# Second batch's key-value similarity, output bias, and the pieces of a layer norm between softmax clips: a decoder layer on one Trainium2 core

## The chip, the cores and the metric

The kernel runs on one NeuronCore of a Trainium2 chip. The metric is the device time of one execution in microseconds (us), the median of the runs shown. The rows come from one further execution taken by the hardware profiler.

## The reference

Inputs are `x` (2 batches x 256 tokens x 256 features), a context (2 x 512 x 256) with a mask of its tokens, and the weights. Three stages follow each other, each with a residual and a layer norm over the features. What matters here:

```
Xn = layernorm(X, gamma, beta); Q, K, V = split(Xn @ W_in + b_in)
K, V = rotary(K), rotary(V)
A = sum over tokens of K/|K| * V/|V|          # one number per feature and batch
A = 0.5 * A + 0.5
x = layernorm(x + (A * Q) @ W_out + b_out + x)
ctx = softmax(mask(clip(q k^T / 4, -50, 50))) v    # 16 heads of 16, over 512 context tokens
delta = layernorm(ctx @ Wo^T + bo) ...              # scaled, beside a residual
x = layernorm(x + cross attention's result)
x = layernorm(x + down(silu(gate(x) * s) * up(x) * s) * s)
```

## The kernel before

Each engine has a program of its own, written out by hand, and they meet only in semaphores. Both batches pass through all three stages; the work of batch 1 in the first stage lies between the softmax steps of batch 0, and the second layer norm of batch 0 between the softmax steps of batch 1.

The middle of the kernel is a loop over 2 batches and 16 steps s (STEPS). A step is four heads against 128 context tokens. TensorE makes scores in pairs of steps (`scores`, L1053), ScalarE takes the exponential of 128x1024 scores (L504, "exp" below), VectorE clips it in place (L762, "clip"), and TensorE multiplies it by the values (`weigh`, L1066) into the bank `pv`. `weights` has four places, so exp of step s waits for weigh of s-4. The scores of batch 0 have two pairs of PSUM banks, those of batch 1 three, so scores of a pair of steps wait for an exp two or three steps earlier. TensorE's order is `unit(u)` for u = 0 to 15: scores of the next two steps, then weigh of two earlier steps, then side work from `side_jobs(b, w)`: for batch 0 the first-stage products of batch 1 (`aq`, `a`, `k`, `y`, `v`, `x1t`, `q`), for batch 1 the output projection of batch 0 (`delta`, w = 1) and the transposes of its normed result (`x2t`, w = 6). `begin` waits for the last users of the banks that a job takes, by the list `plan()`.

VectorE's order is the loop at L757: after the clip of a given step stand side jobs by number (`if b == 0 and s == 3`). An instruction whose result the next one needs goes through `link`, which waits for it.

Similarity (`similarity(b)`, L991 to L999): VectorE has made `kv_prod`, K*V for two tiles of 128 tokens, and GpSimd `pair_inv`, 1/(|K||V|) by token. TensorE sums over tokens with kv_prod as the stationary side and a column of pair_inv as the moving side: two feature halves by two token tiles, four products, each two instructions in the trace. The result goes to `gate_rows(b)`, which scales the weight for `y_proj(b)`. In batch 0 it is ahead of the loop, in batch 1 it is the side job of unit 1, and the first product of batch 1's keys, `k_proj(1, 0)`, is behind it.

Output projection (`out_proj(b)`, L1072): for each of two token tiles two products of one row of ones by the high and the low part of the bias `bo` (L1079), then the two products with `wo_sb` (L1083). The tile t = 0 waits ahead of its L1083 for `turn_heads` of VectorE (L732). `output_bias` (ScalarE, L459) and `bo_low` (VectorE, L685, after the clip of step 12) make the two parts.

Second layer norm of batch 0, after the clips of batch 1: delta_moments (L566, L569, L571) at s = 6, delta_centre (L739) at 7, stream2_sum (L748) at 8, stream2_moments (L566 to L571) at 9, stream2_normalise (L578) at 11, and turn_pv(1, 0) (L720), which frees bank 6, at 12. GpSimd makes the inverse roots (L369, L315) between. The transposes x2t of batch 0 go to bank 6; ScalarE takes them with x2_high(0) (L465) after the exp of step 15, and VectorE with x2_low(0) (L821) after the clip of step 15. Then comes the feed-forward part; in its midst TensorE does out_proj(1), whose result passes through the second layer norm of batch 1 (L566 to L571, L739, L748, L578) into the transposes x2t of batch 1.

Of the kernel before, what the change touches and what calls it, by code (L numbers as in the profile page):

```python
# [7 lines left out]
ALU = mybir.AluOpType  # L8
# [6 lines left out]
P = 128  # L15
# [31 lines left out]

C_GAMMA, C_BETA, C_BIN, C_BQ, C_BK, C_GS, C_US, C_RS, C_HALF = 0, 2, 4, 6, 8, 10, 16, 22, 23
NCOL = 25

# [18 lines left out]
def side_jobs(b, w):  # L69

    if b == 0:
        return {0: [(("aq", 1), 7)], 1: [(("a", 1), 4), (("k", 1, 0), 5)], 2: [(("y", 1), 7)],
                3: [(("k", 1, 1), 5)], 4: [(("v", 1, 0), 4), (("x1t", 1), 6)],
                5: [(("q", 1, 0), 5), (("q", 1, 1), 4)], 6: [(("v", 1, 1), 6)]}.get(w, [])
    return {1: [(("delta", 0), 7)], 6: [(("x2t", 0), 6)]}.get(w, [])

# [45 lines left out]
def decoder_layer(nc, x, ctx_t, mask_cols, cols, rows, rope_cos, rope_sin, w_in, w_out,  # L122
                  wq_t, wk_t, wv_t, wo_t, gate_t, up_t, down_t, out):
    with ExitStack() as stack:  # L124
        def sb(name, shape, dt=F32):
            return stack.enter_context(nc.sbuf_tensor(name, shape, dt))
        def sem(name):
            return stack.enter_context(nc.semaphore(name))
# [31 lines left out]
        w_gated = sb("w_gated", [P, DC, D])  # L160
        one_row = sb("one_row", [1, P], F32R)
        bo_hl = [sb(f"bo_{n}", [1, D], F32R) for n in HIGH_LOW]
        v_sb = sb("v_sb", [P, B * KT, NH, 32])
# [53 lines left out]
        w_gated_ready = sem("w_gated_ready")  # L217
        one_row_ready = sem("one_row_ready")
        bo_high_ready, bo_low_ready = sem("bo_high_ready"), sem("bo_low_ready")
        residual_ready = sem("residual_ready")  # L220
# [11 lines left out]
        tail_silu = sem("tail_silu")  # L232
        hidden_high_ready, hidden_low_ready = sem("hidden_high_ready"), sem("hidden_low_ready")
        last_stats, last_mean = sem("last_stats"), sem("last_mean")
        final_ready = sem("final_ready")
# [7 lines left out]
        def bank(*job):  # L243
            return PLAN.at[job][0][0]
# [53 lines left out]
        def _(pool):  # L298
# [9 lines left out]
            nc.gpsimd.memset(v_sb[:, :, :, HD:], 1.0 + PROB_EPS).then_inc(v_ones, 1)  # L308
            nc.gpsimd.memset(one_row[:].bitcast(F32), 1.0).then_inc(one_row_ready, 1)
            pool.wait_ge(const_ready, 1)  # L310
# [80 lines left out]
        def _(act):  # L391
# [65 lines left out]
            def output_bias():  # L457
                act.wait_ge(loaded["late_row"], 16)
                nc.scalar.activation(bo_hl[0][:], row[0:1, R_BO:R_BO + D], ACT.Copy).then_inc(bo_high_ready, 1)  # L459

# [96 lines left out]
        def _(dve):  # L557
            steps = [0]
            def link(ins):
                steps[0] += 1  # L560
                ins.then_inc(dve_step, 1)
                dve.wait_ge(dve_step, steps[0])
# [113 lines left out]
            def scale_down(n):  # L676
# [5 lines left out]
                last.then_inc(down_scaled, 1)  # L682
            def bo_low():
                dve.wait_ge(bo_high_ready, 1)
                nc.vector.tensor_tensor(bo_hl[1][:], row[0:1, R_BO:R_BO + D], bo_hl[0][:],  # L685
                                        ALU.subtract).then_inc(bo_low_ready, 1)

# [56 lines left out]
            def stream2_sum(b):  # L744
                dve.wait_ge(rstd_ready, root_of[b])
                dve.wait_ge(x1b_ready[b], 16)
                for t in range(TT):
                    last = nc.vector.scalar_tensor_tensor(out=delta[:, t, :], in0=delta[:, t, :],  # L748
                                                          scalar=rstd_rs[:, b, t:t + 1], in1=x1b[:, TT * b + t],
                                                          op0=ALU.mult, op1=ALU.add)  # L750
                link(last)
            def stream2_moments(b):
                moments(b, lambda t: delta[:, t, :])
# [3 lines left out]
            for b in range(B):  # L757
                for s in range(STEPS):
# [9 lines left out]
                    if b == 0 and s == 2:  # L768
                        split_q_high(0, 1)
                        split_q_low(0, 1)  # L770
                    if b == 0 and s == 3:
                        scale_down(0)
                    if b == 0 and s == 5:
# [15 lines left out]
                    if b == 0 and s == 12:  # L789
                        turn_heads(0, 0)  # L790
                        bo_low()
                    if b == 0 and s == 13:
# [11 lines left out]
                    if b == 1 and s == 3:  # L804
                        turn_heads(0, 1)
                    if b == 1 and s == 6:
                        delta_moments(0)
                    if b == 1 and s == 7:
                        delta_centre(0)
                    if b == 1 and s == 8:  # L810
                        stream2_sum(0)
                    if b == 1 and s == 9:
                        stream2_moments(0)
                    if b == 1 and s == 11:
                        stream2_normalise(0)
                    if b == 1 and s == 12:
                        turn_pv(1, 0)

# [29 lines left out]
            def output(b):  # L848
# [8 lines left out]
                normalise(b, lambda t: delta[:, t, :], lambda t: final[:, TT * b + t, :], final_ready)  # L857
            x2_low(0)
            normalise_heads(1, 0)
            turn_heads(1, 0)  # L860
# [42 lines left out]
        def _(pe):  # L903
# [87 lines left out]
            def similarity(b):  # L991
                begin("a", b)
                pe.wait_ge(prod_ready[b], 2)
                pe.wait_ge(pair_ready[b], 1)
                for c in range(DC):
                    for t in range(TT):
                        last = nc.tensor.matmul(ps[:, bank("a", b), c:c + 1], kv_prod[:, b, t, P * c:P * (c + 1)],
                                                pair_inv[:, b, t:t + 1], start=(t == 0), stop=(t == TT - 1))
                last.then_inc(*full("a", b))  # L999
# [72 lines left out]
            def out_proj(b):  # L1072
                begin("delta", b)
                pe.wait_ge(one_row_ready, 1)
                pe.wait_ge(bo_low_ready, 1)
# [139 lines left out]
```

## Time and profile before

| what | us |
|---|---|
| median of 3 runs | 123.81 |
| lowest, highest | 123.31, 124.46 |
| profiled execution, its own time | 124.14 |
| span of its trace (first to last instruction) | 121.9 |
| between the two | 2.24 |
| mean granted TensorE clock | 0.975 |

The span is shorter than the execution's time by what lies around it. Start times in rows are from the span's start; "x8" counts instructions that one row merges, and a figure in brackets is the idle time of the engine ahead of the row and what ended it. TensorE's matmul spans overlap, so a later row's start, not the sum of durations, says how long a piece took.

### The profile page before, as it was taken

To read this page: it belongs to the slowest core of one execution; us is meant where nothing else is said; L and a number is where in the kernel's file an instruction comes from. 1 tells how busy PE (TensorE), PEld (TensorE's weight loads), DVE (VectorE), ACT (ScalarE), POOL (GpSimd) and SP (SyncE) were. 2 spreads that over 40 slices of the span, in tenths; PEclk is the share of its full clock that TensorE was granted. 3 is DMA by queue.
4 is the path that set the end of the run, shared out by engine and by line. 5 is a ranking of instruction groups with operands and counts; after the bars stand their busy time and mean duration, and the time that the engine had idled before them with its cause. 6 is when DMAs were issued, how large, how long until landed. Compare 5 with 4: busy or idle time off the path is not lost. (4 is left out here: it accounts for less than half of the span.)

```text
span 121.9 us, 2264 instructions
## 1 busy us (share of the span) xinstructions
PE 106.0 (87%) x856; PEld 73.4 (60%) x856; DVE 85.4 (70%) x209; ACT 70.5 (58%) x105; POOL 30.3 (25%) x44
## 2 busy tenths in 40 slices
PE   4968999899899999899989998699999908999930
PEld 4832666466467565655736534236979908999830
DVE  0536988875699997978889269999508394636562
ACT  4012569887999888678899099875343121235200
POOL 7303833740680303400200003300041520200011
PEclk9999999999999999999999999999999997699995
DMA  2899999999229580130085000000000000020002
GB/s 80 284 307 363 377 412 375 291 225 173 50 46 210 104 166 2 22 64 5 0 161 102 0 0 0 0 5 0 3 5 0 0 0 0 0 86 0 5 0 86
DMA packets 7882, 12.22 MB, mean 100 GB/s; under 512 B 832, under 2 KB 5184, under 8 KB 7872
## 3 DMA queue, kind: packets, MB, share of 16 engines
q1 hardware_dynamic: 6304, 8.26, 19.9%
q0 software_dynamic: 1280, 3.80, 16.5%
q8 instruction: 7, 0.11, 0.4%
q10 hardware_dynamic: 288, 0.02, 0.2%
q14 instruction: 3, 0.02, 0.1%
HBM read 7.75 MB, written 0.52 MB: 68 GB/s over the span
## 5 line engine op out<-in xcount | busy, mean ns | idle before, releaser
L504 ACT ACTIVATE weights<-ps,mask_bias 128x1024 f32<-128x1024 f32 x32 | 33.9, 1112 | 6.5 <-PE ps L1053 6.0
L762 DVE TENSOR_SCALAR weights<-weights 128x1024 f32<-128x1024 f32 x32 | 21.6, 684 | 7.8 <-ACT weights L504 7.7
L1066 PE MATMUL ps<-weights,v_sb 128*32 128x256 f32 x256 | 18.0, 387 | 1.4 <-DVE weights L762 1.4
L1066 PEld LDWEIGHTS ps<-weights,v_sb 128*32 128x32 f32 x256 | 6.1, 108 | 11.2 <-DVE weights L762 4.9
L315 POOL TENSOR_TENSOR rstd<-var_eps,power 128x2 f32<-128x2 f32 x7 | 5.9, 842 | 19.2 <-DVE var_eps L571 19.2
L474 ACT ACTIVATE hidden_high<-silu 128x512 fp32r<-128x512 f32 x6 | 3.8, 631 | 10.9 <-DVE silu L834 6.4
L1053 PE MATMUL ps<-q_high,k_high 32*128 32x512 f32 x64 | 8.1, 491 | 1.6 <-ACT weights L504 1.4
L541 ACT ACTIVATE silu<-ps,col 128x256 f32<-128x256 f32 (+1 forms) x12 | 5.0, 467 | 7.7 <-PE ps L935 7.6
L972 PE MATMUL ps<-w_in_sb,z_t 128*128 128x512 f32 x16 | 7.4, 597 | 0.7 <-DVE z_t L582 0.7
L1053 PEld LDWEIGHTS ps<-q_high,k_high 32*128 32x128 f32 x64 | 3.2, 181 | 7.8 <-issue 7.6
L935 PE MATMUL ps<-x_high,gate_high 128*128 128x256 f32 x24 | 7.3, 305 | 0.2 <-issue 0.2
L935 PE MATMUL ps<-x_low,gate_high 128*128 128x256 f32 x24 | 7.2, 298 | 0.0
L935 PE MATMUL ps<-x_high,gate_low 128*128 128x256 f32 x24 | 7.1, 297 | 0.0
L1053 PE MATMUL ps<-q_low,k_high 32*128 32x512 f32 x64 | 6.7, 392 | 0.0
L1053 PE MATMUL ps<-q_high,k_low 32*128 32x512 f32 x64 | 6.6, 390 | 0.0
L325 POOL TENSOR_TENSOR crossed<-kv,sin 128x128 f32<-128x128 f32 x8 | 4.9, 631 | 6.6 <-DVE kv L609 6.6
L935 PE MATMUL ps<-down_high,hidden_high 128*128 128x256 f32 x20 | 6.1, 303 | 0.2 <-DVE hidden_high L843 0.2
L376 POOL TENSOR_TENSOR hidden_low<-silu,hidden_high 128x512 fp32r<-128x512 f32 x2 | 2.6, 1276 | 13.8 <-ACT hidden_high L474 13.8
L1014 PE MATMUL ps<-ident 128*128 128x128 f32 x20 | 4.5, 424 | 1.6 <-POOL ident L306 1.6
L424 ACT ACTIVATE squares<-kv 128x256 bf16<-128x256 f32 x8 | 3.3, 409 | 4.4 <-DVE kv L609 4.4
L935 PE MATMUL ps<-x_high,up_high 128*128 128x256 f32 x20 | 5.8, 290 | 0.0
L935 PE MATMUL ps<-down_low,hidden_high 128*128 128x256 f32 x20 | 5.8, 288 | 0.0
(149 smaller groups left out, 262.6 us busy)
## 6 DMA issues: line engine op xcount, KB each, us to landing
ctx_sb<-ctx_t SPq DMA_DIRECT2D x2, 512.0 KB, 7.6
gate_sb<-gate_t SPq DMA_DIRECT2D x1, 768.0 KB, 10.1
down_sb<-down_t SPq DMA_DIRECT2D x1, 768.0 KB, 13.8
gate_low<-gate_sb POOLq DMA_DIRECT2D x1, 768.0 KB, 5.8
down_low<-down_sb POOLq DMA_DIRECT2D x1, 768.0 KB, 5.8
row<-rows SPq DMA_DIRECT2D x1, 640.0 KB, 8.6
up_sb<-up_t SPq DMA_DIRECT2D x1, 640.0 KB, 11.3
up_low<-up_sb POOLq DMA_DIRECT2D x1, 640.0 KB, 6.2
```

The lines of the kernel that those rows point to most:

```text
L315: nc.gpsimd.tensor_tensor(rstd[:, b, :], var_eps[:, b, :], power[:, 0:TT], ALU.pow).then_inc(rstd_ready, 1)
L325: last = nc.gpsimd.tensor_tensor(crossed[:, t, :, odd::2], kv[:, t, :, 1 - odd:ROT:2], sin[:, t, odd::2].unsqueeze(1).to_broadcast([P, 2, ...
L424: nc.scalar.activation(squares[:, t, n, :], kv[:, t, n, :], ACT.Square, accum_out=norm_sq[:, b, t, n:n + 1]).then_inc(norms_ready[b], 1)
L474: nc.scalar.activation(hidden_hl[0][:, 2 * m:2 * m + 2], silu[:, n % 2], ACT.Copy).then_inc(hidden_high_ready, 1)
L504: nc.scalar.activation(weights[:, (e - 1) % NE], ps[:, k0:k0 + 2, :].rearrange("p a (h s) -> p (a h) s", h=2), ACT.Exp, scale=SCORE_SCALE, ...
L541: last = nc.scalar.activation(silu[rows, n % 2, i, :], ps[rows, bank("gate", b, m), S * i:S * (i + 1)], ACT.Silu, scale=col[rows, C_GS + f ...
L762: nc.vector.tensor_scalar(w, w, E_HIGH, E_LOW, ALU.min, ALU.max).then_inc(clipped, 1)
L935: last = nc.tensor.matmul(dst, stationary(u, i), moving(w, i), start=(first and n == 0), stop=(end and n == len(terms) - 1))
L972: last = nc.tensor.matmul(ps[:, bank("kv", b, t), :], z_t[:, i, P * n:P * (n + 1)], w_in_sb[:, i, D:3 * D], start=(i == 0), stop=(i == DC ...
L1014: nc.tensor.transpose(ps[:, 7, 0:P], ident[:], ident[:])
L1053: ins = nc.tensor.matmul(ps[:, bank("scores", b, s) + r % 2, :].rearrange("p (h s) -> p h s", h=2), k_hl[u][rows, c, keys], q_hl[v][rows, ...
L1066: last = nc.tensor.matmul(ps[32 * j:32 * (j + 1), bank("pv", b, c), S * half:S * (half + 1)], v_sb[:, b * KT + kt, (2 * c + half) * HG + j ...
```

## The change

Three edits and a change of places.

- Similarity of batch 1: VectorE now scales both tiles of kv_prod by pair_inv and adds them (`weighted_products(1)`, two linked instructions over 128x256, after the clip of step 3; `scale_down(0)` moves from there to step 4). TensorE then needs two products with a column of ones, in place of four, and waits for `prod_summed`. GpSimd sets one more small constant.
- Output bias: both parts of bo stand in two partitions of one tile, made by `split_bo` (two instructions over 2x256 in place of one over 1x256, after the clip of step 12), so that each token tile takes one product over two rows in place of two over one row. Two columns are added to `cols` for it.
- Second layer norm of batch 0: delta_moments moves from s = 6 to 5, delta_centre from 7 to 6, stream2_sum from 8 to 7; the statistics of the two tiles are apart (s = 8 and 9, the aggregates and variance at 9), and the two normalise instructions at s = 10 and 11. turn_pv(1, 0) moves behind x2_low(0), and x2t of batch 0 from bank 6 to bank 2.

```diff
-    return {1: [(("delta", 0), 7)], 6: [(("x2t", 0), 6)]}.get(w, [])
+    return {1: [(("delta", 0), 7)], 6: [(("x2t", 0), 2)]}.get(w, [])
...
+            nc.gpsimd.memset(one_rows[:].bitcast(F32), 1.0)
+            nc.gpsimd.memset(ones_col[:], 1.0).then_inc(ones_ready, 1)
...
-            def bo_low():
+            def split_bo():
                 dve.wait_ge(bo_high_ready, 1)
...
+                link(nc.vector.tensor_scalar(bo_masked[:], row[0:2, R_BO:R_BO + D], col[0:2, C_PART:C_PART + 1], None,
+                                             ALU.mult))
+                nc.vector.scalar_tensor_tensor(out=bo_parts[:], in0=bo_high[:], scalar=col[0:2, C_PART + 1:C_PART + 2],
+                                               in1=bo_masked[:], op0=ALU.mult, op1=ALU.add).then_inc(bo_parts_ready, 1)
+            def weighted_products(b):
+                dve.wait_ge(prod_ready[b], 2)
+                dve.wait_ge(pair_ready[b], 1)
+                link(nc.vector.tensor_scalar(kv_prod[:, b, 1, :], kv_prod[:, b, 1, :], pair_inv[:, b, 1:2], None,
+                                             ALU.mult))
+                nc.vector.scalar_tensor_tensor(out=kv_prod[:, b, 0, :], in0=kv_prod[:, b, 0, :],
+                                               scalar=pair_inv[:, b, 0:1], in1=kv_prod[:, b, 1, :], op0=ALU.mult,
+                                               op1=ALU.add).then_inc(prod_summed, 1)
...
+            def stream2_stats(b, t):
+                nc.vector.bn_stats(stats[:, b, t, :], delta[:, t, :]).then_inc(stats_taken, 1)
+            def stream2_variance(b):
+                dve.wait_ge(stats_taken, TT)
+                for t in range(TT):
+                    last = nc.vector.bn_aggr(mean_var[:, b, t, :], stats[:, b, t, :])
+                link(last)
+                nc.vector.tensor_scalar(var_eps[:, b, :], mean_var[:, b, :, 1], 1.0, EPS,
+                                        ALU.mult, ALU.add).then_inc(var_ready, 1)
...
                     if b == 0 and s == 3:
+                        weighted_products(1)
+                    if b == 0 and s == 4:
                         scale_down(0)
...
+                    if b == 1 and s == 5:
+                        delta_moments(0)
                     if b == 1 and s == 6:
-                        delta_moments(0)
+                        delta_centre(0)
                     if b == 1 and s == 7:
-                        delta_centre(0)
+                        stream2_sum(0)
                     if b == 1 and s == 8:
-                        stream2_sum(0)
+                        stream2_stats(0, 0)
                     if b == 1 and s == 9:
-                        stream2_moments(0)
-                    if b == 1 and s == 11:
-                        stream2_normalise(0)
-                    if b == 1 and s == 12:
-                        turn_pv(1, 0)
+                        stream2_stats(0, 1)
+                        stream2_variance(0)
+                    if b == 1 and 10 <= s < 10 + TT:
+                        normalise(0, lambda t: delta[:, t, :], lambda t: x2[:, t, :], x2_ready[0], tiles=[s - 10])
...
             x2_low(0)
+            turn_pv(1, 0)
             normalise_heads(1, 0)
...
+                if b > 0:
+                    pe.wait_ge(ones_ready, 1)
+                    pe.wait_ge(prod_summed, 1)
                 for c in range(DC):
+                    if b > 0:
+                        last = nc.tensor.matmul(ps[:, bank("a", b), c:c + 1], kv_prod[:, b, 0, P * c:P * (c + 1)],
+                                                ones_col[:], start=True, stop=True)
+                        continue
...
-                    for n in range(2):
-                        nc.tensor.matmul(out_tile, one_row[:], bo_hl[n][:], start=(n == 0), stop=False)
+                    nc.tensor.matmul(out_tile, one_rows[:], bo_parts[:], start=True, stop=False)
```

## Rows read from the trace of the kernel before

**Rows 1.** The page: busy time of each engine, share of the span, instructions.

```profile
PE 106.0 (87%) x856; PEld 73.4 (60%) x856; DVE 85.4 (70%) x209; ACT 70.5 (58%) x105; POOL 30.3 (25%) x44
```

**Rows 2.** TensorE's longest wait: who for whom, us in total, times, longest.

```profile
PE ps L928 <- DVE x2b L578: 3.5, 1, 3.5
```

**Rows 3.** Timeline of TensorE around the similarity of batch 1.

```profile
37.66 1.05 PE L997 MATMUL ps<-pair_inv,kv_prod 128*128 128x1 f32 x8
38.57 0.48 PE L935 MATMUL ps<-ctx_high,wk_high 128*128 128x512 f32 x1
```

**Rows 4.** Timeline of VectorE over the same stretch; clip 3 and what follows it.

```profile
38.28 0.69 DVE L762 TENSOR_SCALAR weights<-weights 128x1024 f32<-128x1024 f32 x1
38.88 1.27 DVE L679 SCALAR_TENSOR_TENSOR down_sb<-down_sb,col,row 128x256 f32<-128x256 f32 x3
```

**Rows 5.** Timeline of TensorE: the wait for bank 6 in batch 0.

```profile
51.48 0.66 PE L928 MATMUL ps<-ident,x 128*128 128x128 f32 x4 [0.33 <-DVE pv_turned L720]
```

**Rows 6.** Timeline of VectorE: low part of bo, and its next idle time.

```profile
55.20 0.37 DVE L685 TENSOR_TENSOR bo_low<-row,bo_high 1x256 fp32r<-1x256 f32 x1
...
58.25 0.69 DVE L762 TENSOR_SCALAR weights<-weights 128x1024 f32<-128x1024 f32 x1 [0.64 <-ACT weights L504]
```

**Rows 7.** Timeline of TensorE: output projection of batch 0, products of tile 0 and of tile 1.

```profile
66.35 1.13 PE L1083 MATMUL ps<-wo_sb,ctx_out_t 128*128 128x256 f32 x4
67.41 0.38 PE L1079 MATMUL ps<-bo_high,one_row 1*128 1x256 f32 x1
67.63 0.28 PE L1079 MATMUL ps<-bo_low,one_row 1*128 1x256 f32 x1
67.84 1.13 PE L1083 MATMUL ps<-wo_sb,ctx_out_t 128*128 128x256 f32 x4
```

**Rows 8.** Timeline of VectorE: heads turned, and the clips around the norm's pieces.

```profile
65.86 0.44 DVE L732 STREAM_TRANSPOSE ctx_out_t<-heads_turned 128x256 f32<-128x256 f32 x1
...
71.05 0.69 DVE L762 TENSOR_SCALAR weights<-weights 128x1024 f32<-128x1024 f32 x1 [3.26 <-ACT weights L504]
71.66 0.76 DVE L566 BATCH_NORM_STATS2 stats<-ps 128x6 f32<-128x256 f32 x2
...
74.99 0.88 DVE L748 SCALAR_TENSOR_TENSOR turned<-turned,rstd_rs,x_sb 128x256 f32<-128x256 f32 x2
...
77.65 1.29 DVE L762 TENSOR_SCALAR weights<-weights 128x1024 f32<-128x1024 f32 x2
79.01 0.73 DVE L578 TENSOR_SCALAR x2b<-turned,mean_var,rstd 128x256 f32<-128x256 f32 x2
```

**Rows 9.** Timeline of ScalarE: the exps of batch 1 from step 6, and x2_high(0).

```profile
69.91 6.60 ACT L504 ACTIVATE weights<-ps,mask_bias 128x1024 f32<-128x1024 f32 x6 [2.84 <-PE ps L1053]
76.80 2.13 ACT L504 ACTIVATE weights<-ps,mask_bias 128x1024 f32<-128x1024 f32 x2 [0.29 <-PE ps L1053]
79.97 2.12 ACT L504 ACTIVATE weights<-ps,mask_bias 128x1024 f32<-128x1024 f32 x2 [1.04 <-PE ps L1053]
81.97 0.60 ACT L465 ACTIVATE x_high<-ps 128x512 fp32r<-128x512 f32 x1
```

**Rows 10.** Timeline of TensorE: scores and weighs of batch 1, and the first gate product.

```profile
71.12 0.50 PE L1053 MATMUL ps<-q_high,k_high 32*128 32x512 f32 x4 [0.25 <-issue]
...
73.38 0.50 PE L1053 MATMUL ps<-q_high,k_high 32*128 32x512 f32 x4 [0.29 <-ACT weights L504]
...
78.39 0.64 PE L1066 MATMUL ps<-weights,v_sb 128*32 128x256 f32 x8 [1.06 <-DVE weights L762]
78.96 0.51 PE L1053 MATMUL ps<-q_high,k_high 32*128 32x512 f32 x4
...
83.67 0.36 PE L935 MATMUL ps<-x_high,gate_high 128*128 128x256 f32 x1 [0.16 <-issue]
```

**Rows 11.** Windows: us, busy of PE, PEld, DVE, ACT, POOL, granted clock, DMA.

```profile
40.10:62.00 21.90, 21.20 (x224) 13.13 (x227) 19.56 (x47) 18.18 (x23) 4.40 (x4) 1.00 0.26 50
102.00:105.30 3.30, 3.30 (x18) 3.30 (x17) 2.60 (x8) 0.36 (x1) 0.00 (x0) 0.51 0.00 0
```

More of the change, by code:

```diff
@@ L46 @@
 HL_PAIRS = ((0, 0), (0, 1), (1, 0))
-C_GAMMA, C_BETA, C_BIN, C_BQ, C_BK, C_GS, C_US, C_RS, C_HALF = 0, 2, 4, 6, 8, 10, 16, 22, 23
-NCOL = 25
+C_GAMMA, C_BETA, C_BIN, C_BQ, C_BK, C_GS, C_US, C_RS, C_HALF, C_PART = 0, 2, 4, 6, 8, 10, 16, 22, 23, 25
+NCOL = 27
 R_BKV, R_BOUT, R_BV, R_BO, R_LG, R_LB, R_DS = 0, 512, 768, 1024, 1280, 1536, 1792
@@ L160, in decoder_layer @@
         w_gated = sb("w_gated", [P, DC, D])
-        one_row = sb("one_row", [1, P], F32R)
-        bo_hl = [sb(f"bo_{n}", [1, D], F32R) for n in HIGH_LOW]
+        one_rows = sb("one_rows", [2, P], F32R)
+        bo_high, bo_parts = (sb(name, [2, D], F32R) for name in ("bo_high", "bo_parts"))
+        bo_masked = sb("bo_masked", [2, D])
+        ones_col = sb("ones_col", [P, 1])
         v_sb = sb("v_sb", [P, B * KT, NH, 32])
@@ L217, in decoder_layer @@
         w_gated_ready = sem("w_gated_ready")
-        one_row_ready = sem("one_row_ready")
-        bo_high_ready, bo_low_ready = sem("bo_high_ready"), sem("bo_low_ready")
+        ones_ready = sem("ones_ready")
+        bo_high_ready, bo_parts_ready = sem("bo_high_ready"), sem("bo_parts_ready")
+        prod_summed = sem("prod_summed")
         residual_ready = sem("residual_ready")
@@ L233, in decoder_layer @@
         hidden_high_ready, hidden_low_ready = sem("hidden_high_ready"), sem("hidden_low_ready")
+        stats_taken = sem("stats_taken")
         last_stats, last_mean = sem("last_stats"), sem("last_mean")
@@ L308, in _ @@
             nc.gpsimd.memset(v_sb[:, :, :, HD:], 1.0 + PROB_EPS).then_inc(v_ones, 1)
-            nc.gpsimd.memset(one_row[:].bitcast(F32), 1.0).then_inc(one_row_ready, 1)
+            nc.gpsimd.memset(one_rows[:].bitcast(F32), 1.0)
+            nc.gpsimd.memset(ones_col[:], 1.0).then_inc(ones_ready, 1)
             pool.wait_ge(const_ready, 1)
@@ L458, in output_bias @@
                 act.wait_ge(loaded["late_row"], 16)
-                nc.scalar.activation(bo_hl[0][:], row[0:1, R_BO:R_BO + D], ACT.Copy).then_inc(bo_high_ready, 1)
+                nc.scalar.activation(bo_high[:], row[0:2, R_BO:R_BO + D], ACT.Copy).then_inc(bo_high_ready, 1)
             def x2_high(b):
@@ L682, in scale_down @@
                 last.then_inc(down_scaled, 1)
-            def bo_low():
+            def split_bo():
                 dve.wait_ge(bo_high_ready, 1)
-                nc.vector.tensor_tensor(bo_hl[1][:], row[0:1, R_BO:R_BO + D], bo_hl[0][:],
-                                        ALU.subtract).then_inc(bo_low_ready, 1)
+                link(nc.vector.tensor_scalar(bo_masked[:], row[0:2, R_BO:R_BO + D], col[0:2, C_PART:C_PART + 1], None,
[10 more added lines that the diff above has]
+                                               op1=ALU.add).then_inc(prod_summed, 1)
             tokens_in(0)
@@ L751, in stream2_sum @@
                 link(last)
+            def stream2_stats(b, t):
[7 more added lines that the diff above has]
+                                        ALU.mult, ALU.add).then_inc(var_ready, 1)
+                roots[0] += 1
+                root_of[b] = roots[0]
             def stream2_moments(b):
@@ L790, in _ @@
                         turn_heads(0, 0)
-                        bo_low()
+                        split_bo()
                     if b == 0 and s == 13:
@@ L1073, in out_proj @@
                 begin("delta", b)
-                pe.wait_ge(one_row_ready, 1)
-                pe.wait_ge(bo_low_ready, 1)
+                pe.wait_ge(ones_ready, 1)
+                pe.wait_ge(bo_parts_ready, 1)
                 for t in range(TT):
                     out_tile = ps[:, bank("delta", b), D * t:D * (t + 1)]
-                    for n in range(2):
-                        nc.tensor.matmul(out_tile, one_row[:], bo_hl[n][:], start=(n == 0), stop=False)
+                    nc.tensor.matmul(out_tile, one_rows[:], bo_parts[:], start=True, stop=False)
                     if t == 0:
@@ L1177 @@
     halves = np.concatenate([even, 1 - even], axis=1)
+    part = np.zeros((P, 2), f32)
+    part[0, 1], part[1] = 1, (1, -1)
     cols = np.concatenate([chunked(L0_attn_gamma), chunked(L0_attn_beta), chunked(np.asarray(L0_attn_b_in)[:D]),
@@ L1181 @@
                            np.broadcast_to(np.asarray(L0_xattn_residual_scale), (P, 1)),
-                           halves], axis=1)
+                           halves, part], axis=1)
     rows = np.concatenate([np.asarray(a) for a in (
```

## The prediction
> **What bounds the kernel now.** I read the page first: TensorE is busy 87% of the span, VectorE 70%, ScalarE 58% [rows 1], so no engine is full everywhere and the bound has to be found by stretch. In the chain that ended last only the last 10 us are shown, in the tail, which the change doesn't touch. So I went on to the timelines of single engines. The window from 40.1 to 62.0 us shows TensorE busy 21.20 of 21.90 us [rows 11]: the part of batch 0's softmax loop in which batch 1's first stage lies is TensorE's, and what is put into TensorE's queue there comes out at the end of the stretch. One idle place in it is a wait of 0.33 us for the bank that VectorE's turn_pv frees [rows 5]. In batch 1's loop ScalarE sets the pace: six exps take 6.60 us, 1.10 each, with no gap, until it has to wait 0.29 us and then 1.04 us for scores [rows 9]. These scores are late because TensorE itself waited 1.06 us for a clip [rows 10], and that clip (s = 10) is late because VectorE does the norm's moments in one piece ahead of it. Behind the loop, the gate products begin at 83.67 [rows 10], and TensorE is full again up to the one large hole, 3.5 us, in which it waits for x2 of batch 1 [rows 2]. That hole hangs on out_proj(1), so what out_proj(1) gives back is given back at the end.
>
> I count on the profiled execution: 124.14 us, a span of 121.9 and 2.24 around it. The median of the runs is 123.81, 0.33 less; differences are carried over to the median.
>
> **Part 1, the second similarity: +1.35 us.** Its products began at 37.66 and the key product behind them at 38.57, so 0.91 us for eight instructions [rows 3]. Four are left: 0.91 / 2 = 0.46. But TensorE now waits for VectorE, and VectorE is late there. Clip 3 starts at 38.28 and what follows it at 38.88 [rows 4]; before clip 3 nothing on VectorE changes. From 38.88 the two new instructions run: a scaling of 128x256 is two for 0.73 us in the row of L578, about 0.37 for one [rows 8], with 0.03 for the link (between two linked instructions such as L566 and L569 that gap is small), and the scale-and-add of 128x256 is two for 0.88, 0.44 each [rows 8]. 38.88 + 0.40 + 0.44 = 39.72. A product starts some 0.10 us after such a release, so 39.82, and the key product at 39.82 + 0.46 = 40.28 in place of 38.57: +1.71. Behind the wait stand k(1, 0), the scores of steps 6 and 7, and through them every exp, clip and weigh that follows. In that stretch TensorE is the bound [rows 11], so the shift stays, except in the one hole: x1t starts at 51.48 after 0.33 idle [rows 5]. Its releaser turn_pv stands behind VectorE's 0.84 us of new work, but VectorE had been running behind the exps there, and I find the norm ahead of it only 1.3 us later. So the hole closes: 1.71 - 0.35 = +1.36, I take 1.35. Bounds: all the slack of this stretch used (21.90 - 21.20 = 0.70) gives +1.0; no slack used gives +1.8.
>
> The larger load of VectorE itself costs nothing here: TensorE arrives 1.7 us later at every clip, and 0.84 us of work fits into that. GpSimd's second memset lies in the first 4 us, where GpSimd waits for VectorE; the two new columns of `cols` are 1 KB in a load of 12.5 KB. Both at nothing.
>
> **Part 2, the output bias: -0.63 us.** In tile 1 of out_proj(0) the two rows of L1079 start at 67.41 and 67.63 and the next product at 67.84 [rows 7], so one product fewer saves 0.21 us. In tile 0 it saves nothing: the product behind starts at 66.35 [rows 7] because turn_heads ends at 65.86 + 0.44 = 66.30 [rows 8]. In out_proj(1) the heads are ready long before, and both tiles save: 0.42. Two rows in the array where there was one change nothing that I can see in the duration, since all products of 256 columns in these rows have the same 0.28 to 0.38; if they cost more, at most the 0.21 each is lost. So -0.21 in batch 1's loop and -0.42 behind it, bounds -0.84 (tile 0 too) and 0. split_bo costs VectorE 0.40 + 0.44 for 0.37 [rows 6], that is +0.47, after clip 12. It is hidden by the 0.64 us that VectorE waits for exp 14 three clips later [rows 6]; without that cover it would be +0.47.
>
> **Part 3, the smaller pieces: -1.02 us.** The first late row was delta_moments, but it fits in VectorE's 3.26 us of idle ahead of clip 6 [rows 8] once it is queued after clip 5: the projection ends near 68.9, clip 6 starts at 71.05. From clip 6 on, counting from the end of exp 6: clip 0.60 + centre 0.91, clip 0.60 + sum 0.91, clip 0.60 + one bn_stats 0.38, clip 0.60 + bn_stats, aggregates, variance about 0.8, and clip 10 is done 0.60 later: 6.0 us after exp 6. The exps run every 1.1, so exp 10 ends 4.4 us after exp 6 and TensorE reaches weigh of step 10 another 1.6 us later: the clip is just in time. So the waits of weigh go, and the scores come at ScalarE's pace. That pace is in the rows: scores at 71.12 and 73.38, 2.26 us apart [rows 10]. From 71.12 to the last scores at 78.96 it took 7.84 us [rows 10]; three steps of 2.26 are 6.78; so exp 14, at 79.97 before [rows 9], comes 1.06 us earlier, and I take 1.02 for a little slack lost. What is late next is the inverse root: GpSimd took 1.16 us for it beside the clips, so the first normalise holds VectorE some 0.7 us in front of clip 11. Clip 11 is still done as its weigh is reached. Then clip 12 and its weigh, x2t (bank 2 is free since exp 13), and x2_high behind exp 15: x2t ends about 0.2 us before exp 15 does. That is thin, and 0.3 may be lost. turn_pv(1, 0) now lies behind x2_low, which frees the gate products, so it delays only gated(0, 0); a transposition of 256 columns took 0.44 us [rows 8], one of 512 takes under 0.9, and what follows gated(0, 0) waits for later silus in ScalarE's queue anyway. Nothing. Bounds of part 3: -1.33 (both waits of ScalarE for scores, 0.29 + 1.04 [rows 9]) and -0.5 (the thin places lose half).
>
> **Sum.** 1.35 - 0.21 - 1.02 - 0.42 = -0.30. The profiled execution would be 123.84, the median 123.81 - 0.30 = 123.5 us. The gate products, at 83.67 before, would begin at 83.67 + 1.35 - 0.21 - 1.02 = 83.8. With all bounds on one side the sum goes from 1.0 - 0.84 - 1.33 = -1.2 (122.6) to 1.8 - 0 - 0.5 + 0.47 = +1.8 (125.6); both need everything at once.
>
> **Rivals.** (A) The pieces bring nothing of their own: VectorE is late for clip 10 or 11 as before, since with rstd 1.16 us away clip 11 now waits where it didn't. For it: the inverse root's wait stands in front of a clip, where before two clips lay between [rows 8]. Against: exp 15 needs weigh 11 only some 0.7 us after it is done in my count. Then part 3 is 0 and the sum +0.72: 124.5 us.
>
> (B) Slower, by the clock. TensorE's new idle time ahead of the similarity is 39.82 - 37.66 = 2.2 us. After the hole of 3.5 us [rows 2] the granted clock was 0.51 over 102.0 to 105.3 us, which is the lower level of 1.2 GHz, with TensorE busy all the time [rows 11]; through the stretch from 40.1 to 62.0, and after the idle 1.06 us ahead of a weigh [rows 10], it stayed at 1.00, the 2.4 GHz. The new hole lies between. The same stretch at the low level would lose 3.3 x (1 - 0.51) = 1.6 us, where TensorE is the bound [rows 11]. 123.5 + 1.6 = 125.1 us, slower than before by 1.3. It decides as soon as the granted clock falls below 1 between 39 and 44 us. The Trainium skill (TensorE: Matmul & The Clock Gate, Part 1: The HAM clock gate) has the array fall back to 1.2 GHz when it has been idle and regain 2.4 GHz only after sustained work; the row after the long hole agrees with that, and no row here shows a hole of 2 us.
>
> (C) Faster: the wait is given back. If batch 0's loop has slack that the timeline doesn't show (products that run closer together when they come late, ScalarE's work between the exps), the shift of 1.35 shrinks to about 0.3 before batch 1's loop. For it: 0.70 us of idle in the stretch, and ScalarE with 3.7 us idle there (18.18 busy of 21.90). Against: TensorE's rows follow each other without gap. The sum is then -1.35: 122.5 us.
>
> **Chances.** The forecast as worked out 0.60 (its own range 123.0 to 124.1), A 0.15, B 0.12, C 0.13. About 1% (1.24 us) is what a measurement of this kernel can tell from no change. Faster by over 1% (below 122.6): most of C and a little of the forecast's edge, 0.13. Slower by over 1% (above 125.0): a little over half of B, and A with part 1 at its upper bound, 0.12. Within 1%: 0.75. The range from 122.5 to 125.1 leaves about one half of B and one half of C outside, some 0.13.
>
> **What would show it.** In the profile after: TensorE idle some 2.2 us ahead of the similarity of batch 1, its products at 39.8, k(1, 0) at 40.3, x1t at 52.8 with hardly a wait; scores of batch 1 every 2.26 us with no wait of a weigh over 0.3 us; ScalarE's exps from step 6 to 15 without a gap; one row of L1079's successor per tile with 0.2 us to the next; gate near 83.8; x2t of batch 1 after a hole still near 3.5 us. I am wrong if the wait ahead of the similarity is under 1.5 us, if the shift at 60 us is not near 1.35, if exp 14 comes less than 8.9 us or more than 9.3 us after exp 6, or if the granted clock falls at 40 us.

## The result and the profile after

| kernel | median, us | lowest to highest | runs |
|---|---|---|---|
| before | 124.13 | 123.31 to 124.55 | 4 |
| changed | 125.73 | 125.27 to 126.89 | 4 |

The ratio is 1.0126, 95% interval 1.0072 to 1.018: the change makes the kernel slower by about 1.3%. The forecast was 123.5 us, range 122.5 to 125.1, so the time lies above the range. As a difference the forecast was -0.30 us; measured are +1.60 us by these medians (a fourth execution of the kernel before moved its median from 123.81 to 124.13). On another chip, in twelve executions beside 17 of the kernel before, the changed kernel took 125.21 against 124.76 us, ratio 1.0039 (0.9993 to 1.0084), with times from 123.88 to 127.0: there the loss is not told apart from none. So its size varies, and two traces of the changed kernel show one reason. A ratio leaves out executions over 1.5% above the fastest of their own kernel, most of them with a longer time at the low clock, so a median can lie above what its ratio says. The profiled execution took 126.89 us, its span is 124.8.

The page, in 40 slices of 3.1 us, with one row of busy tenths and the granted TensorE clock:

```profile
PE   5976999899892999999998998999999916999940
PEclk9999999999999559999999999999999998699995
```

In the thirteenth slice (37.4 to 40.6 us) TensorE is 20% busy, and behind that hole the clock is halved for two slices. Before, the clock dipped only in the tail [rows 11]. The waits of TensorE name the hole:

```profile
PE ps L958 <- DVE x2b L583: 3.8, 1, 3.8
PE ps L1030 <- DVE kv_prod L699: 2.2, 1, 2.2
...
PE ps L1103 <- DVE weights L788: 0.3, 1, 0.3
```

The first is the old hole in the tail, 3.5 us before [rows 2], the second is new (L1030 is the similarity), and of the waits for clips, among them the 1.06 us of [rows 10], 0.3 is left. The timeline of VectorE and that of TensorE at the hole:

```profile
38.77 0.68 DVE L788 TENSOR_SCALAR weights<-weights 128x1024 f32<-128x1024 f32 x1
39.37 0.35 DVE L697 TENSOR_SCALAR kv_prod<-kv_prod,pair_inv 128x256 f32<-128x256 f32 x1
39.75 0.48 DVE L699 SCALAR_TENSOR_TENSOR kv_prod<-kv_prod,pair_inv 128x256 f32<-128x256 f32 x1
```

```profile
40.38 0.98 PE L1030 MATMUL ps<-ones_col,kv_prod 128*128 128x1 f32 x4 [2.19 <-DVE kv_prod L699]
41.23 0.77 PE L965 MATMUL ps<-ctx_high,wk_high 128*128 128x512 f32 x1
41.80 0.63 PE L965 MATMUL ps<-ctx_low,wk_high 128*128 128x512 f32 x1
...
44.07 0.80 PE L1090 MATMUL ps<-q_high,k_high 32*128 32x512 f32 x4
...
49.19 0.51 PE L1090 MATMUL ps<-q_high,k_high 32*128 32x512 f32 x4
```

The two new instructions of VectorE cost what was worked out, 0.86 us from 39.37 to the end at 40.23, and the products start 0.15 us behind them. But the key products take 0.63 us each, where before such rows had 0.39 or 0.40 and started 0.23 us apart; now they start 0.43 apart. Two windows tell why (columns as in [rows 11]; the second lies behind the stretch):

```profile
40.40:46.95 6.55, 6.55 (x37) 4.06 (x38) 3.71 (x10) 1.94 (x4) 0.86 (x1) 0.50 0.59 115
47.20:62.00 14.80, 14.80 (x146) 9.38 (x146) 12.85 (x31) 11.85 (x16) 2.17 (x2) 1.00 0.11 20
```

For 6.5 us TensorE ran at 0.50, the level of 1.2 GHz, busy all the time, with 2.2 us of idle time ahead. Then it is back at 1.00. Following the same pieces of work in both traces gives the account (start times in us):

| piece | before | after | shift |
|---|---|---|---|
| scores of steps 4 and 5 of batch 0, ahead of the change | 35.75 | 36.10 | +0.35 |
| key product behind the similarity | 38.57 | 41.23 | +2.66 |
| scores of steps 8 and 9 | 44.07 | 49.19 | +5.12 |
| x1t | 51.48 | 56.23 | +4.75 |
| exp of step 6 of batch 1 | 69.91 | 74.52 | +4.61 |
| first gate product | 83.67 | 87.22 | +3.55 |
| x2t of batch 1 | 101.10 | 104.19 | +3.09 |
| end of the span | 121.9 | 124.8 | +2.9 |

The 0.35 at the start is not the similarity's: TensorE's wait for the context's load was 1.2 us in this execution and 0.5 in that of before, and wait_half_as_long below, which leaves the start alone, has a shift of 0.31 at the same scores. Between the key product and the scores of steps 8 and 9 the low clock costs 5.12 - 2.66 = 2.46 us. The similarity ran at the low clock too and took 0.85 us (40.38 to 41.23), where the same products take 0.46 at the full clock (hole_filled, below); that is 0.39 more, 2.85 us in all. What follows moves near to the forecast: -0.37 at x1t (forecast -0.35), -0.14 up to exp 6 (the bias, -0.21), -1.06 from exp 6 to the gate products (-1.02) and -0.46 up to x2t (-0.42). The exps of batch 1 show the gain of the smaller pieces: from step 6 on ten of them without a gap, where there were two gaps [rows 9]:

```profile
74.52 11.12 ACT L509 ACTIVATE weights<-ps,mask_bias 128x1024 f32<-128x1024 f32 x10 [2.71 <-PE ps L1090]
85.58 0.60 ACT L470 ACTIVATE x_high<-ps 128x512 fp32r<-128x512 f32 x1
```

### The profile page after: what moved, and what is told of

It reads as the page before. It is cut to its first block and busy times, and to the rows that moved or that the text cites. A ratio compares the mean times of both kernels' runs of the same rounds, so it can differ in the third digit from the quotient of the medians.

```text
span 124.8 us, 2254 instructions
## 1 busy us (share of the span) xinstructions
PE 107.1 (86%) x848; PEld 73.7 (59%) x848; DVE 87.3 (70%) x212; ACT 70.7 (57%) x105; POOL 29.8 (24%) x45
## 5 line engine op out<-in xcount | busy, mean ns | idle before, releaser
L1103 PE MATMUL ps<-weights,v_sb 128*32 128x256 f32 x256 | 18.6, 398 | 0.3 <-DVE weights L788 0.3
L401 ACT ACTIVATE k_high<-ps,col 128x512 fp32r<-128x512 f32 x4 | 2.8, 688 | 5.6 <-PE ps L965 3.9
L965 PE MATMUL ps<-down_high,hidden_low 128*128 128x256 f32 x20 | 5.8, 288 | 0.0
```

The source lines that it names most:

```text
L965: last = nc.tensor.matmul(dst, stationary(u, i), moving(w, i), start=(first and n == 0), stop=(end and n == len(terms) - 1))
L1103: last = nc.tensor.matmul(ps[32 * j:32 * (j + 1), bank("pv", b, c), S * half:S * (half + 1)], v_sb[:, b * KT + kt, (2 * c + half) * HG + j ...
```

## The experiments

Each kernel ran in at least six executions, and the kernel before ran on the same chip. Its own median goes from 124.13 to 124.76 us between chips and sessions, so rows with different values of "before" are compared by their ratios.

| kernel | median, us | before, us | ratio (95%) |
|---|---|---|---|
| similarity_alone | 126.72 | 124.14 | 1.016 (1.0095 to 1.0224) |
| bias_and_pieces | 123.58 | 124.14 | 0.9887 (0.9822 to 0.9951) |
| hole_filled | 123.95 | 124.14 | 0.9993 (0.9959 to 1.0027) |
| summed_at_step_1 | 123.34 | 124.14 | 0.9897 (0.9838 to 0.9955) |
| wait_alone | 129.13 | 124.74 | 1.0329 (1.0274 to 1.0384) |
| wait_half_as_long | 126.51 | 124.74 | 1.0066 (1.0018 to 1.0113) |
| bias_alone | 124.15 | 124.74 | 0.9955 (0.9921 to 0.9989) |
| pieces_alone | 123.91 | 124.74 | 0.9892 (0.983 to 0.9953) |
| changed_again | 125.21 | 124.76 | 1.0039 (0.9993 to 1.0084) |
| no_similarity_tail_filled | 121.57 | 124.76 | 0.9782 (0.9726 to 0.9838) |
| step_1_tail_filled | 122.15 | 124.76 | 0.9831 (0.9777 to 0.9885) |
| before_tail_filled | 123.20 | 124.13 | 0.9942 (0.9908 to 0.9976) |

**Which part costs.** similarity_alone is the kernel before with the similarity's edit only; bias_and_pieces is the changed kernel with this edit undone:

```diff
                     if b == 0 and s == 3:
-                        weighted_products(1)
-                    if b == 0 and s == 4:
                         scale_down(0)
...
-                if b > 0:
-                    pe.wait_ge(ones_ready, 1)
-                    pe.wait_ge(prod_summed, 1)
```

> Theory (the wait for prod_summed and the clock that it lets fall cost the time): +1.4 us for the wait and up to +3.4 us more in executions in which the granted clock falls after it, so 125.5 to 128.5 us against 123.8 to 124.1 for the kernel before. Rival (the later clips and pieces of the norm cost it): no change within 0.5 us.

> The changed kernel without its second similarity. Theory: -0.21 - 0.42 for the bias and -1.0 for the pieces, about 122.4 us, exps of batch 1 from step 6 without a gap. Rival (the pieces or the bias are what makes it slower): at or above the kernel before.

The similarity alone is 1.6% slower, the two other parts together are 1.1% faster. The loss is the similarity's, and the rival that put it on the clips and the norm's pieces falls. bias_and_pieces at 123.58 us is less fast than the 122.4 expected; its ratio, -1.4 us, is near the -1.6 expected. In its profiled execution the gate products start 0.82 us earlier than before, but the tail ran at the low clock for longer: 0.66 on average from 97 to 107 us, against 0.83 in the kernel before.

```profile
97.00:107.00 10.00, 7.00 (x39) 7.03 (x40) 5.96 (x20) 2.06 (x4) 1.50 (x2) 0.66 0.00 0
```

**Wait or clock.** hole_filled gives TensorE work in the hole, with FILL at 14, and the wait stays:

```diff
                     pe.wait_ge(ones_ready, 1)
+                    for _ in range(FILL):
+                        nc.tensor.transpose(ps[:, bank("a", b), 0:P], ident[:], ident[:])
                     pe.wait_ge(prod_summed, 1)
```

> The changed kernel with 14 transposes of the identity, 0.15 us each, in TensorE's queue ahead of the wait for prod_summed; their result is overwritten. Theory (idle time of 2.2 us lets the clock fall): granted clock 1.00 from 40 to 62 us in each execution, 123.5 us as forecast. Rival (the clock falls whatever TensorE does there, or the loss is the wait's alone): 125 to 126 us as the changed kernel.

The timeline of TensorE in it:

```profile
37.92 1.75 PE L1029 MATMUL ps<-ident 128*128 128x128 f32 x14
40.09 0.61 PE L1033 MATMUL ps<-ones_col,kv_prod 128*128 128x1 f32 x4 [0.42 <-DVE kv_prod L700]
40.55 0.48 PE L966 MATMUL ps<-ctx_high,wk_high 128*128 128x512 f32 x1
40.87 0.40 PE L966 MATMUL ps<-ctx_low,wk_high 128*128 128x512 f32 x1
```

And its window over the loop of batch 0:

```profile
38.00:62.00 24.00, 23.50 (x230) 15.37 (x234) 21.56 (x52) 18.67 (x23) 3.45 (x4) 1.00 0.32 62
```

The key product starts at 40.55, 1.98 us after that of the kernel before: the sum of VectorE comes no earlier. But the clock stays at 1.00, the key products are back at 0.40 us, the scores of steps 8 and 9 start at 45.95 (+1.88 in place of +5.12), and the kernel takes 123.95 us, not told apart from the kernel before. So in this trace fourteen products that compute nothing give back what the clock had cost. By the times alone the return is less sure: the interval 0.9959 to 1.0027 lies clear of the 1.0072 to 1.018 of the changed kernel's first runs, but touches the 0.9993 to 1.0084 of those on another chip, and the two kernels did not run side by side. In this kernel the forecast's sum can be read without the clock: x1t +1.64, gate products 84.12 (+0.45), x2t of batch 1 101.27 (+0.17), span 121.9 (0.0), where the forecast had +1.36, +0.13, -0.30, -0.30. Three of its twelve executions took 125.5 us with a mean clock of 0.948, so the expectation of a full clock in each of them is not shown; which idle time lowered it there, no trace shows.

changed_again is the changed kernel, for comparison with its versions:

> The changed kernel once more, on one chip with two versions of it. Theory (a wait of 2.2 us that costs 1.4 us, and a lower clock behind it in most executions, for one or two stretches of some 3.4 us): 125.2 to 127.5 us, times in groups some 1.6 us apart. Rival (the first profile was an exception): 123.5 to 124.3 us.

```profile
40.26 0.63 PE L1030 MATMUL ps<-ones_col,kv_prod 128*128 128x1 f32 x4 [2.19 <-DVE kv_prod L699]
40.76 0.78 PE L965 MATMUL ps<-ctx_high,wk_high 128*128 128x512 f32 x1
...
47.62 0.50 PE L1090 MATMUL ps<-q_high,k_high 32*128 32x512 f32 x4
```

```profile
40.80:44.20 3.40, 3.40 (x15) 2.32 (x19) 2.39 (x7) 0.50 (x1) 0.73 (x1) 0.52 0.72 139
44.20:62.00 17.80, 17.70 (x185) 10.91 (x178) 14.92 (x34) 14.81 (x19) 2.48 (x2) 1.00 0.15 27
```

The idle time is the same 2.19 us, but the low clock lasts 3.4 us here, half as long, and begins only behind the similarity. The key product stands at +2.19 and the scores of steps 8 and 9 at 47.62, +3.55: a loss of 1.36 us to the clock, where the first profile had 2.46 (2.85 with the similarity). The median of 125.21 is at the lower end of what was expected, groups of times 1.6 us apart don't show, and the two lowest, 123.88 and 124.03, lie in the rival's range. These two had mean clocks of 0.983 and 0.985, which leaves some 4 us at half speed in the whole span (an estimate: 122 x 0.017 / 0.5). As 0.7 to 3 us at the end of the span are at the low level in the profiles too, that leaves no room for both a low stretch of 3.4 us at the similarity and another in the tail: in these two, one of them was missing or shorter. The first profile was no exception, but one of the dearer executions.

**The wait by itself.** wait_alone is the kernel before with nothing but a wait ahead of the similarity, for an event of VectorE near 40.1 us; wait_half_as_long waits there for clip 3, by (clipped, 4) in the place of (down_scaled, 1):

```diff
                 pe.wait_ge(pair_ready[b], 1)
+                if b > 0:
+                    pe.wait_ge(down_scaled, 1)
```

> The kernel before, whose TensorE waits ahead of the similarity of batch 1 for scale_down(0) too, which VectorE ends near 40.1 us: nothing is computed otherwise or elsewhere. Theory (the wait and the clock after it are the whole loss): idle 2.4 us, +2.0 us after the 0.35 that x1t's wait gives back, and up to 3.3 us more where the granted clock falls: 126 to 129 us, the profile with a clock of 0.50 for some us after 40 us or none. Rival (VectorE's two more instructions are needed for the loss): 124 to 124.5 us.

> The kernel before, whose TensorE waits there for clip 3, near 39.0 us: idle 1.3 us. Theory (short idle leaves the clock alone, so only the wait is paid): +1.0 us, 124.9 to 125.2, granted clock 1.00 from 38 to 62 us in the profile. Rival (the clock falls after any wait at this place): 126.5 us or more, clock 0.50 in the profile.

wait_alone loses 3.3% without any work added, at idle time 2.6 us; its median of 129.13 lies just above the 126 to 129 expected. So a wait there is enough for such a loss, and the two new instructions of VectorE aren't needed for it. Its own wait, and the clock behind it:

```profile
PE ps L999 <- DVE down_sb L679: 2.6, 1, 2.6
```

```profile
42.00:44.00 2.00, 2.00 (x5) 1.52 (x5) 0.68 (x3) 0.00 (x0) 0.00 (x0) 0.50 1.05 205
```

In the second kernel the profiled execution, with 1.4 us idle, shows a low clock all the same. Its wait, and a window of one microsecond of it:

```profile
PE ps L999 <- DVE weights L762: 1.4, 1, 1.4
```

```profile
42.00:43.00 1.00, 1.00 (x6) 0.43 (x8) 0.50 (x2) 0.32 (x1) 0.00 (x0) 0.50 0.77 154
```

That refutes a part of my theory: I had expected 1.00 after a short wait. Its executions go from 124.73 to 128.05 us. The lowest is 0.8 us above the lowest of the kernel before beside it (123.94), near the wait's own price of 1.0; the median is 1.8 us above and hits the rival's 126.5. So the clock can fall behind 1.4 us at this place too. The hole of 1.06 us in the kernel before, and that of 0.42 in hole_filled, had the clock at 1.00 behind them in their traces; these places differ in what TensorE did ahead of them as well.

**The other two parts.** bias_alone is the kernel before with one product over two rows; pieces_alone has the norm's pieces, their places and the bank.

```diff
-                    for n in range(2):
-                        nc.tensor.matmul(out_tile, one_row[:], bo_hl[n][:], start=(n == 0), stop=False)
+                    nc.tensor.matmul(out_tile, one_rows[:], bo_parts[:], start=True, stop=False)
```

> The kernel before with the output bias as one product over two rows. Theory: out_proj(0) 0.21 us shorter and out_proj(1) 0.42, so -0.4 to -0.6 us, 123.5 to 123.7. Rival (two rows cost what two products cost, or the tail waits for something else): no difference.

> The kernel before with the second norm of batch 0 in smaller pieces, a clip earlier, turn_pv(1, 0) behind x2_low(0), and x2t of batch 0 in bank 2. Theory: exps from step 6 to 15 with at most 0.2 us of gap, gate products 1.0 us earlier, 123.1 us. Rival (the rstd wait in front of clip 11 takes the gain back): within 0.3 us of the kernel before.

Both expectations gave times for a kernel before near 124.1 us; here it took 124.74, so the differences are what can be read. The bias gives 0.45% (0.1 to 0.8%), that is 0.56 us against the expected 0.4 to 0.6. In the profile after, tile 1 of out_proj(0) shows it, one product of 0.38 us with 0.31 to the next, in place of 0.43 for both [rows 7]:

```profile
71.08 1.13 PE L1119 MATMUL ps<-wo_sb,ctx_out_t 128*128 128x256 f32 x4
72.14 0.38 PE L1115 MATMUL ps<-bo_parts,one_rows 2*128 2x256 f32 x1
72.45 1.13 PE L1119 MATMUL ps<-wo_sb,ctx_out_t 128*128 128x256 f32 x4
```

So the saving for a tile is 0.12 us here, not 0.21: before, the two products took 0.22 and 0.21 us up to the next start, and the single one takes 0.31. Both tiles of out_proj(1) show the same 0.31 in place of 0.43. Three tiles make 0.36 us and not the 0.63 of the forecast; the interval of bias_alone, 0.1 to 1.0 us, holds both. The pieces give 1.1%, 1.3 us, with an interval of 0.6 to 2.1 us around the forecast's 1.02.

**A better place for the sum.** summed_at_step_1 does the same work on VectorE two clips earlier:

```diff
                     if b == 0 and s == 1:
                         products(1)
+                        weighted_products(1)
                         v_bias(0, 2)
...
                     if b == 0 and s == 3:
-                        weighted_products(1)
-                    if b == 0 and s == 4:
                         scale_down(0)
```

> The changed kernel with weighted_products(1) right after products(1) at step 1, and scale_down(0) back at step 3. Theory: no wait of TensorE ahead of the similarity, the products 0.45 us shorter, VectorE 0.8 us later for clip 2, which TensorE's weigh of step 2 may feel by 0.3 us: -0.2 for the similarity, -1.6 for the rest, about 122.1 us and faster than either kernel. Rival (VectorE's extra 0.84 us of work in its full stretch is the cost wherever it stands): 123.5 us or more.

```profile
36.59 0.64 PE L1102 MATMUL ps<-weights,v_sb 128*32 128x256 f32 x8
37.86 0.64 PE L1102 MATMUL ps<-weights,v_sb 128*32 128x256 f32 x8 [0.63 <-DVE weights L788]
38.43 0.61 PE L1029 MATMUL ps<-ones_col,kv_prod 128*128 128x1 f32 x4
38.90 0.48 PE L964 MATMUL ps<-ctx_high,wk_high 128*128 128x512 f32 x1
```

The long wait is gone, and weigh of step 2 waits 0.63 us for its clip, which takes back the 0.45 us of the shorter similarity: the key product stands at 38.90, 0.33 after that of before. With 123.34 us it is 1% faster than the kernel before, 1.2 us short of the 122.1 expected, and can't be told from bias_and_pieces (0.9897 and 0.9887). The second similarity, even at the better of the two places tried, gives nothing that can be measured.

**The same cause in the tail.** TensorE's hole of 3.5 us ahead of x2t of batch 1 was followed by the low clock in the kernel before as well [rows 2, 11]. If idle time is the cause, work in that hole must pay (TAIL_FILL is 27):

```diff
                 begin(*job)
+                for _ in range(TAIL_FILL if job == ("x2t", 1) else 0):
+                    nc.tensor.transpose(ps[:, bank(*job), 0:P], ident[:], ident[:])
                 pe.wait_ge(ready, need)
```

> bias_and_pieces with 27 transposes of the identity, 0.125 us each, in TensorE's queue ahead of its wait for x2 of batch 1, where it had idled 3.5 us; they are overwritten. Theory (idle TensorE loses its clock, there too): granted clock 1.00 from 100 to 108 us and 1.2 to 3 us less than bias_and_pieces, 120.5 to 122 us. Rival (the clock falls in the tail for another reason, or the products there are hidden): 122.5 to 124 us.

> summed_at_step_1 with the same 27 transposes ahead of the wait for x2 of batch 1. Theory: as much less than summed_at_step_1, 120.5 to 122 us, and within 0.4 us of no_similarity_tail_filled, since the shorter similarity gives 0.45 us and the later clip takes it. Rival (summing on VectorE pays once the clock is steady): faster than no_similarity_tail_filled by over 0.5 us.

> The kernel before with the same 27 transposes ahead of the wait for x2 of batch 1. Theory (the fill pays by the clock alone, whatever stands ahead): 1.3 to 2 us less than the kernel before and 1.2 to 1.6 us more than no_similarity_tail_filled, so near 122.8 us. Rival (the fill pays only where bias and pieces have changed the hole): within 0.5 us of the kernel before.

The timeline of no_similarity_tail_filled at that place, and its window:

```profile
96.89 3.11 PE L955 MATMUL ps<-ident 128*128 128x128 f32 x27
100.73 0.66 PE L959 MATMUL ps<-ident,x2b 128*128 128x128 f32 x4 [0.72 <-DVE x2b L584]
```

```profile
97.00:107.00 10.00, 9.04 (x78) 8.60 (x77) 6.66 (x21) 2.92 (x6) 1.50 (x2) 1.00 0.01 4
```

The clock is 1.00 from 97 to 107 us; the same window of bias_and_pieces has 0.66. The ratio falls from 0.9887 to 0.9782, that is by 1.3 us, on another chip; the median, 121.57 us, is the lowest of all versions here. step_1_tail_filled is at 122.15 us, beyond the 0.4 us from it that were expected and above the range of 120.5 to 122; the rival, that it would be the faster by over 0.5 us, falls, so summing on VectorE doesn't pay with a steadier clock either. before_tail_filled gains 0.58%, 0.7 us by the ratio and 0.9 by the medians, less than the 1.3 to 2 us expected: the low clock in the tail of the kernel before costs less than the 1.6 us that 3.3 us at half speed would (that it does so in part behind waits of TensorE for VectorE is a guess). It is not there in every execution either: four of the 17 of the kernel before on this chip had a mean clock of 0.996, which leaves room for about 1 us at half speed (an estimate: 122 x 0.004 / 0.5), and took 123.17 to 124.08 us. Between this kernel and no_similarity_tail_filled lie 1.6 us by the medians and 2.0 by the ratios, against 1.2 to 1.6 expected; the two ran on different chips, so that is no more than an indication of what bias and pieces give.

## Why the prediction was wrong

The step that failed is the choice of what happens to the clock behind the new idle time: the sum has no term for it. The prediction had it as rival B, with a hole of 2.2 us (measured 2.19), the place (39 to 44 us), the level and a price of 1.6 us, and gave it 0.12. In the five profiles in which TensorE waits there with nothing to do the clock falls each time:

| profile | idle ahead of the similarity, us | low clock behind it, us |
|---|---|---|
| changed kernel, first profile | 2.19 | 6.5 |
| changed_again | 2.19 | 3.4 |
| similarity_alone | 1.84 | 3.4 |
| wait_alone | 2.59 | 6.5 |
| wait_half_as_long | 1.41 | 3.4 |

In the nine without such a wait, among them hole_filled and the kernel before, it stays at 1.00 from 38 to 62 us. The likeliest case was the rival. Even its price was short for the first profile, since the low clock lasted 6.5 us and cost 2.85; in changed_again it lasted 3.4 us and cost 1.36. The prediction had only one sample of a fall, of 3.3 us, and took its length for fixed.

The rule of the Trainium skill (TensorE: Matmul & The Clock Gate, Part 1: The HAM clock gate) has the array fall back to 1.2 GHz when it has been idle and regain 2.4 GHz only after sustained work. The five profiles agree: a fall behind 1.4 to 2.6 us of idle time, and 1.00 again after 3.4 or 6.5 us of unbroken work. The prediction cited the rule and gave it too little weight. It also took the idle time of 1.06 us with no fall behind it as evidence for 2.2, but one idle time in one execution is thin evidence where the same kernel shows different clocks from one execution to the next.

Part 1's own wait: forecast +1.71 at the key product. Measured +1.98 in hole_filled, and +2.31 in the changed kernel once the 0.35 of its start is taken off; in the latter a part is the low clock already. The products took 0.46 us as worked out at the full clock, and started 0.06 us (hole_filled) and 0.15 us (the changed kernel) behind their releaser, for 0.10 assumed. What was late is the releaser: VectorE was done at 40.03 and 40.23, for 39.72 in the forecast, since clip 3 began at 38.56 and 38.77 in place of 38.28. In similarity_alone, with the same instructions ahead, it began at 37.93, though its scores of steps 4 and 5 start as in hole_filled (35.73 and 35.72). So this start varies by 0.6 us between profiles, and the forecast took one of them. From the scores of steps 8 and 9 to x1t 0.24 us came back in hole_filled and 0.37 in the changed kernel; from the key product on it is 0.34 in hole_filled, forecast 0.35.

Part 2: -0.63 forecast, -0.56 by bias_alone with a wide interval, -0.36 by the rows of the tiles: the term was mis-sized, 0.12 us for a tile and not 0.21. Its two places measured -0.14 (x1t to exp 6) and, with all else between gate and x2t, -0.46 in the changed kernel and -0.28 in hole_filled; that tile 0 of out_proj(0) saves nothing was right, since turn_heads still sets its start.

Part 3: -1.02 forecast, -1.06 from exp 6 to the gate products in the profile after; in hole_filled -1.19 from x1t to the gate products, together with the bias of out_proj(0) (forecast -1.23). The exps run without a gap, the rstd wait in front of clip 11 is there (0.59 us of idle on VectorE) and delays no exp. Rival A falls: pieces_alone is faster. Rival C, the wait given back, falls too: nothing but the 0.35 came back in batch 0's loop.

With the clock in the loop of batch 0 taken out the sum was -0.30 forecast and 0.0 to +0.2 in hole_filled, so the wait and the bias were 0.3 to 0.5 us too good as well. What was missing above all is the clock: 1.4 to 2.9 us in the two profiles, on a kernel that is otherwise even.

## What to carry to other kernels

Moving a small reduction from TensorE to a busier engine trades 0.45 us of products for a wait as long as that engine's backlog (2.2 us here); read from its timeline when it will reach the new instruction, and put it ahead of the backlog or leave it: two clips earlier it cost nothing here, and gained nothing either. Price a new idle time of TensorE twice: once for itself, and once for the products behind it at half the clock, as the likely case and not as an accident: here idle times of 1.4 to 2.6 us had a fall behind them in five profiles of five. Where such a hole can't be closed, products that compute nothing, sized a little shorter than the hole, held the clock at 1.00 behind it in all four profiles that have them, and gave 0.7 us in the tail of one kernel and some 1.3 us, by the ratios, in that of another.

## What the runs showed that was not expected

The granted clock fell behind 1.4 us of idle time (wait_half_as_long), and the low stretch lasted 3.4 us in one profile and 6.5 us in another with the same 2.19 us of idle time ahead of it. The fall need not come at once: in wait_half_as_long the products start again at 39.53 and the low stretch runs from 41.2 to 44.6 us. And it can come behind less than a microsecond. In the profile of no_similarity_tail_filled, at the start of the kernel, two idle times of TensorE, 0.89 and 0.73 us with one group of four products between them, were followed by a low stretch from 8.3 to 11.7 us:

```profile
6.45 0.76 PE L945 MATMUL ps<-ident,z 128*128 128x128 f32 x4 [0.89 <-DVE z L584]
7.94 5.37 PE L1003 MATMUL ps<-w_in_sb,z_t 128*128 128x512 f32 x8 [0.73 <-DVE z_t L588]
```

```profile
8.30:11.70 3.40, 3.40 (x5) 1.33 (x4) 0.24 (x1) 0.00 (x0) 0.00 (x0) 0.50 1.06 369
```

In the other profiles, with 0.2 to 0.7 us and the same 0.73, the same eight products took 3.67 us in place of 5.37, at the full clock, and in the changed kernel's an idle time of 1.16 us at 12.7 us was not followed by a fall. So 1.4 us is no lower bound for what is dangerous. That spreads the times of one and the same kernel: changed_again from 123.88 to 127.0 us. The versions whose tail is filled are steadier: 121.14 to 122.41 us in six executions and 122.64 to 124.08 in twelve, with mean clocks from 0.97 to 1.00, while the kernel before went from 123.09 to 127.98 us beside the first of them and from 123.17 to 125.47 beside the second. What decides about the length of a low stretch stays open.
